# The partition maximum of two weight matrices moved from GpSimd to TensorE, with the first loads and all instruction orders listed anew

### What is the reference?

```python
def _w8a8_linear(x, w, b):          # q and out
    qx, sx = _dyn_quant(x)          # scale of each row: max|x| / 127
    qw, sw = _quant_weight(w)       # scale of each weight row
    y = jnp.einsum('bnc,oc->bno', qx, qw) * (sx * sw[:, 0])
    return y + b
...
q = _w8a8_linear(x, wq, bq);  k = cond @ wk.T + bk;  v = cond @ wv.T + bv
attn = softmax(q k^T / sqrt(32) + mask);  x1 = x + _w8a8_linear(attn v, wo, bo)
...
def quantize_global(w):
    absmax = jnp.max(jnp.abs(w))    # one number for the whole matrix
    q = jnp.clip(_round_ste(w * (Q / absmax)), -Q, Q)
    return (q, absmax)
...
X1_q, sX1 = quantize_rowwise(X1);  W1_q, sW1 = quantize_global(W1)
X2 = gelu(int8_matmul_dequant_bias(X1_q, W1_q.T, sX1, sW1, B1))
X2_q, sX2 = quantize_rowwise(X2);  W2_q, sW2 = quantize_global(W2)
out = int8_matmul_dequant_bias(X2_q, W2_q.T, sX2, sW2, B2)
```

### Which lines change?

The GpSimd unit is removed. In its place TensorE multiplies the column of 128 partial maxima by the identity, which lays it as a row into a PSUM bank; VectorE reduces the row to one number; TensorE multiplies that by a row of ones, which gives every partition the number in a PSUM bank; VectorE scales it from there. The two products are units of TensorE's list and take turns in the ring of two banks.

```diff
-            def prepare(which, step):                       # GpSimd
-                if step == 4:
-                    pool.wait_ge(w_max, 2 * which + 1)
-                    nc.gpsimd.partition_all_reduce(w_all[:, which:which + 1], w_rs[:, 8 + which:9 + which], P,
-                                                   bass.bass_isa.ReduceOp.max).then_inc(w_max, 1)
...
+            def w_max_unit(which, i):                       # TensorE
+                if i == 0:
+                    pe.wait_ge(w_max, which + 1)
+                    bank = ring_bank("w_max", which, 0)
+                    nc.tensor.matmul(bank[0:1, 0:P], w_rs[:, 8 + which:9 + which], ident[:], start=True, stop=True).then_inc(w_max_T, 1)
+                else:
+                    pe.wait_ge(w_max_row, which + 1)
+                    bank = ring_bank("w_max", which, 1)
+                    nc.tensor.matmul(bank[:, 0:1], ones[0:1, :], w_one[:, which:which + 1], start=True, stop=True).then_inc(w_max_all, 1)
...
+            def w_max_part(which, i):                       # VectorE
+                dve.wait_ge(w_max_T, which + 1)
+                nc.vector.tensor_reduce(w_one[:, which:which + 1], bank_of("w_max", which, 0)[0:1, 0:P], AX.X, ALU.max).then_inc(w_max_row, 1)
...
-                        dve.wait_ge(w_max, 2 * which + 2)
-                        nc.vector.tensor_scalar(col[:], w_all[:, which:which + 1], 1.0 / LEVELS, None, ALU.mult).then_inc(w_col, 1)
+                        dve.wait_ge(w_max_all, which + 1)
+                        nc.vector.tensor_scalar(col[:], bank_of("w_max", which, 1)[:, 0:1], 1.0 / LEVELS, None, ALU.mult).then_inc(w_col, 1)
...
-                        "w_T": (wqo_evac, bi + 1), "so": (so_ready, 1), "q": (q_mul, of + 1), "k": (k_s, 4 * of + bi + 1),
+                        "w_T": (wqo_evac, bi + 1), "so": (so_ready, 1), "w_max": (w_col if bi else w_max_row, of + 1), "q": (q_mul, of + 1), "k": (k_s, 4 * of + bi + 1),
```

The first transfers, which were written out ahead of SyncE's list, become units of it, and their order changes:

```diff
-            load_ctx(0, 0)
-            load_half(st_wk, wkT, 0, 0)
-            load_ctx(0, 1)
-            load_half(st_wk, wkT, 0, 1)
-            sp.dma_start(x_in[:], x[0]).then_inc(x_in_s, 16)
-            sp.dma_start(bq_col[:], bq).then_inc(bqk_in, 16)
-            sp.dma_start(bk_col[:], bk).then_inc(bqk_in, 16)
-            load_rows(st_wq, wq, w_in[2])
-            load_half(st_wv, wvT, 2, 0)
-            load_half(st_wv, wvT, 2, 1)
-            load_rows(st_wo, wo, w_in[3])
...
+load_wq 0.0 load_wk 0.0 prepare 0.0 ctx_load 0.0 prepare 0.1 load_col 0.0 prepare 0.2 ctx_load 0.1 load_wk 0.1 x_load 0.0 prepare
+0.3 load_wo 0.0 load_wv 0.0 load_col 0.1 prepare 0.6 load_wv 0.1 w_load 0.0 ctx_load 1.0 1.1 w_load 0.1 x_load 1.0 xs_out 0.0
```

The lists of all five engines are new throughout. The heads of VectorE's and TensorE's lists, and the size of a warm unit:

```diff
-w_lo 0.0 split 0.0 w_lo 0.1 split 0.1 0.2 w_rows 0.0 0.1 0.2 split 0.3 x_norm 0.0 w_lo 0.2 0.3 w_rows 0.3 0.4 prepare 0.0 w_rows
-0.5 x_quant 0.0 prepare 0.1 0.2 0.3 0.4 0.5 0.6 q 0.0 x_norm 1.0 prepare 0.7 S 0.0 prepare 0.8 x_quant 1.0 S 0.1 0.2 0.3 prepare
+w_rows 0.0 0.1 split 0.0 0.1 0.2 w_lo 0.0 0.1 split 0.3 x_norm 0.0 w_rows 0.2 0.3 x_quant 0.0 w_lo 0.2 w_rows 0.4 w_lo 0.3 prepare
+0.0 x_norm 1.0 prepare 0.1 w_rows 0.5 prepare 0.2 q 0.0 prepare 0.3 S 0.0 prepare 0.4 S 0.1 0.2 x_quant 1.0 w_max 0.0 S 0.3
...
-warm 0.0 0.1 k 0.0 warm 0.2 v 0.0 0.1 warm 0.3 w_T 0.0 v 0.2 so 0.0 w_T 0.1 0.2 0.3 0.4 0.5 0.6 k 0.1 0.2 w_T 0.7 k 0.3 q 0.0 v
-1.0 S 0.0 v 1.1 k 1.0 v 1.2 S 0.1 T 0.0 0.1 k 1.1 1.2 T 0.2 0.3 S 0.2 T 0.4 PV 0.0 T 0.5 0.6 q 1.0 T 0.7 S 0.3 T 0.8 0.9 k 1.3 T
+warm 0.0 0.1 0.2 0.3 0.4 0.5 0.6 0.7 0.8 0.9 0.10 0.11 0.12 k 0.0 0.1 0.2 w_T 0.0 warm 0.13 w_T 0.1 0.2 warm 0.14 w_T 0.3 k 0.3 v
+0.0 0.1 0.2 q 0.0 w_T 0.4 warm 0.15 w_T 0.5 v 1.0 w_T 0.6 S 0.0 w_T 0.7 v 1.1 w_max 0.0 T 0.0 w_max 0.1 v 1.2 S 0.1 k 1.0 so 0.0 T
...
-WARM = 8
+WARM = 4
```

More of the change, by code:

```diff
@@ L43 @@
[L43 to L50, removed]
@@ new lines @@
+prepare 0.8 w_load 0.2 x_T 0.0 ctx_load 2.0 xs_in 0.0 w_load 0.3 mask_load 0.0 load_row 0.0 0.1 mask_load 1.0 xres_load 0.0
+ctx_load 2.1 load_row 0.2 xs_out 1.0 x_load 2.0 xs_in 1.0 ctx_load 3.0 x_T 1.0 ctx_load 3.1 prepare 0.10 0.12 1.0 1.1 x_load 3.0
+xs_out 2.0 x_T 2.0 prepare 1.2 r_move 0.0 xs_in 2.0 prepare 1.3 mask_load 2.0 prepare 1.6 ctx_load 4.0 4.1 prepare 1.8 r_move 1.0
+mask_load 3.0 xs_out 3.0 o_T 0.0 prepare 1.10 x_load 4.0 prepare 1.12 x_T 3.0 xs_in 3.0 y_T 0.0 ctx_load 5.0 xres_load 1.0 x_load
@@ new lines @@
+5.0 r_move 2.0 mask_load 4.0 h_T 0.0 x_T 4.0 xs_out 4.0 ctx_load 5.1 o_T 1.0 h_T 0.1 xs_in 4.0 xres_load 2.0 y_T 1.0 mask_load 5.0
+r_move 3.0 x_load 6.0 down 0.3 xs_out 5.0 xs_in 5.0 x_T 5.0 ctx_load 6.0 h_T 1.0 1.1 ctx_load 6.1 o_T 2.0 y_T 2.0 ctx_load 7.0
+down 1.3 mask_load 6.0 ctx_load 7.1 r_move 4.0 xs_out 6.0 x_load 7.0 xs_in 6.0 xres_load 3.0 o_T 3.0 x_T 6.0 h_T 2.0 2.1 y_T 3.0
+xres_load 4.0 down 2.3 ctx_load 8.0 r_move 5.0 xs_out 7.0 xs_in 7.0 x_load 8.0 x_T 7.0 mask_load 7.0 o_T 4.0 ctx_load 8.1 h_T 3.0
@@ new lines @@
+3.1 ctx_load 9.0 y_T 4.0 xres_load 5.0 r_move 6.0 xs_out 8.0 xs_in 8.0 x_load 9.0 ctx_load 9.1 o_T 5.0 down 3.3 h_T 4.0 4.1
+xres_load 6.0 mask_load 8.0 y_T 5.0 x_T 8.0 ctx_load 10.0 x_load 10.0 xs_out 9.0 r_move 7.0 down 4.3 mask_load 9.0 ctx_load 10.1
+xs_in 9.0 o_T 6.0 h_T 5.0 5.1 xres_load 7.0 y_T 6.0 x_T 9.0 ctx_load 11.0 11.1 h_T 6.0 mask_load 10.0 r_move 8.0 h_T 6.1 x_load
+11.0 xs_out 10.0 xs_in 10.0 x_T 10.0 ctx_load 12.0 x_load 12.0 ctx_load 12.1 r_move 9.0 mask_load 11.0 o_T 7.0 down 5.3 xs_out
@@ new lines @@
+11.0 ctx_load 13.0 xs_in 11.0 x_T 11.0 down 6.3 y_T 7.0 xs_out 12.0 x_load 13.0 mask_load 12.0 xs_in 12.0 x_T 12.0 r_move 10.0
+xres_load 8.0 h_T 7.0 o_T 8.0 h_T 7.1 ctx_load 13.1 xres_load 9.0 y_T 8.0 ctx_load 14.0 r_move 11.0 ctx_load 14.1 down 7.3 h_T 8.0
+o_T 9.0 h_T 8.1 x_load 14.0 xs_out 13.0 xs_in 13.0 x_T 13.0 xres_load 10.0 ctx_load 15.0 y_T 9.0 ctx_load 15.1 mask_load 13.0
+r_move 12.0 o_T 10.0 down 8.3 x_load 15.0 xs_out 14.0 h_T 9.0 mask_load 14.0 h_T 9.1 xs_in 14.0 y_T 10.0 x_T 14.0 xres_load 11.0
@@ new lines @@
+split 5.1 5.2 5.3 6.0 y_norm 2.0 split 6.1 y_quant 1.0 split 6.2 x_norm 6.0 q 5.0 split 6.3 x_quant 6.0 residual 3.0 split 7.0 7.1
+y_norm 3.0 y_quant 2.0 residual 4.0 split 7.2 x_norm 7.0 split 7.3 y_quant 3.0 q 6.0 x_quant 7.0 split 8.0 8.1 y_norm 4.0 x_norm
+8.0 q 7.0 residual 5.0 x_quant 8.0 split 8.2 8.3 y_quant 4.0 x_norm 9.0 y_norm 5.0 split 9.0 residual 6.0 split 9.1 y_quant 5.0 q
+8.0 split 9.2 x_quant 9.0 split 9.3 y_norm 6.0 x_norm 10.0 residual 7.0 split 10.0 10.1 y_quant 6.0 split 10.2 10.3 q 9.0 split
@@ new lines @@
+11.0 11.1 x_quant 10.0 q 10.0 x_norm 11.0 split 11.2 11.3 12.0 x_quant 11.0 split 12.1 y_norm 7.0 x_norm 12.0 split 12.2 12.3 q
+11.0 x_quant 12.0 residual 8.0 split 13.0 y_norm 8.0 split 13.1 13.2 y_quant 7.0 8.0 split 13.3 residual 9.0 q 12.0 split 14.0
+14.1 x_norm 13.0 x_quant 13.0 split 14.2 y_norm 9.0 residual 10.0 y_quant 9.0 split 14.3 x_norm 14.0 q 13.0 split 15.0 15.1 15.2
+y_norm 10.0 x_quant 14.0 split 15.3 y_quant 10.0 q 14.0 x_norm 15.0 residual 11.0 x_quant 15.0 y_norm 11.0 y_quant 11.0 residual
@@ L72 @@
+12.0 q 15.0 y_norm 12.0 y_quant 12.0 residual 13.0 y_quant 13.0
 """
 ACT_UNITS = """
[L74 to L77, removed]
@@ new lines @@
+T 1.6 S 1.9 1.10 T 1.7 1.8 k 2.2 T 1.9 S 1.11 1.12 T 1.10 S 1.13 1.14 T 1.11 PV 1.1 T 1.12 S 1.15 T 1.13 1.14 1.15 PV 1.2 1.3 v
+3.0 S 2.0 split 4.0 S 2.1 2.2 2.3 k 2.3 T 2.0 v 3.1 T 2.1 2.2 S 2.4 T 2.3 split 4.1 S 2.5 split 4.2 S 2.6 2.7 T 2.4 v 3.2 S 2.8
+split 4.3 T 2.5 2.6 k 3.0 T 2.7 k 3.1 S 2.9 2.10 T 2.8 S 2.11 T 2.9 PV 2.0 S 2.12 2.13 T 2.10 gelu 0.0 0.1 T 2.11 gelu 0.2 0.3 T
+2.12 PV 2.1 S 2.14 2.15 T 2.13 2.14 k 3.2 T 2.15 S 3.0 PV 2.2 v 4.0 PV 2.3 v 4.1 h_quant 0.0 S 3.1 T 3.0 k 3.3 S 3.2 3.3 k 4.0 S
@@ new lines @@
+3.4 T 3.1 split 5.0 T 3.2 split 5.1 k 4.1 S 3.5 3.6 3.7 T 3.3 S 3.8 T 3.4 3.5 split 5.2 S 3.9 T 3.6 S 3.10 v 4.2 PV 3.0 T 3.7 S
+3.11 T 3.8 S 3.12 split 5.3 T 3.9 S 3.13 3.14 PV 3.1 S 3.15 T 3.10 gelu 1.0 T 3.11 k 4.2 gelu 1.1 T 3.12 3.13 3.14 gelu 1.2 1.3 T
+3.15 k 4.3 PV 3.2 3.3 h_quant 1.0 split 6.0 S 4.0 4.1 4.2 v 5.0 T 4.0 S 4.3 v 5.1 T 4.1 v 5.2 split 6.1 S 4.4 4.5 T 4.2 4.3 4.4 S
+4.6 T 4.5 S 4.7 4.8 4.9 4.10 split 6.2 T 4.6 4.7 S 4.11 k 5.0 PV 4.0 4.1 S 4.12 split 6.3 S 4.13 T 4.8 k 5.1 T 4.9 S 4.14 4.15 T
@@ new lines @@
+4.10 4.11 gelu 2.0 2.1 T 4.12 gelu 2.2 T 4.13 gelu 2.3 T 4.14 4.15 PV 4.2 k 5.2 PV 4.3 k 5.3 split 7.0 7.1 v 6.0 S 5.0 5.1 5.2 v
+6.1 k 6.0 h_quant 2.0 S 5.3 T 5.0 k 6.1 S 5.4 5.5 T 5.1 split 7.2 S 5.6 T 5.2 5.3 S 5.7 T 5.4 5.5 v 6.2 S 5.8 T 5.6 5.7 split 7.3
+S 5.9 5.10 5.11 T 5.8 PV 5.0 S 5.12 k 6.2 T 5.9 S 5.13 5.14 T 5.10 5.11 PV 5.1 T 5.12 S 5.15 gelu 3.0 3.1 T 5.13 gelu 3.2 T 5.14
+gelu 3.3 T 5.15 k 6.3 PV 5.2 v 7.0 PV 5.3 h_quant 3.0 split 8.0 8.1 k 7.0 v 7.1 S 6.0 6.1 6.2 T 6.0 v 7.2 S 6.3 T 6.1 6.2 S 6.4
@@ new lines @@
+6.5 k 7.1 T 6.3 6.4 6.5 S 6.6 6.7 split 8.2 T 6.6 6.7 S 6.8 6.9 6.10 6.11 PV 6.0 S 6.12 6.13 6.14 T 6.8 6.9 S 6.15 T 6.10 6.11
```

(67 more changed lines are left out.)

206 lines of the change are left out of this document (61 added, 145 removed).

### Where does the old version spend its time?

How to read it: one execution, slowest core, us unless ns; L and a number is a source line. 1 busy time by engine, 2 the same in 40 slices (tenths; PEclk the granted TensorE clock), 3 DMA queues, 4 the chain that set the end, 5 groups by cost and what they waited for, 6 DMA issues and landing times.

```text
span 697.9 us, 14934 instructions
## 1 busy us (share of the span) xinstructions
PE 639.8 (92%) x5168; PEld 475.6 (68%) x5168; DVE 475.1 (68%) x1173; ACT 462.5 (66%) x1158; POOL 219.0 (31%) x457
## 2 busy tenths in 40 slices
PE   2773996989999999999899999989999999999989
...
PEclk8896998999999999999999999999999999999999
...
GB/s 307 273 92 58 65 263 129 157 157 19 84 24 98 94 75 27 58 105 23 132 10 113 79 66 23 71 75 33 59 97 67 79 49 61 40 58 41 39 38 23
DMA packets 80586, 58.67 MB, mean 84 GB/s; under 512 B 57984, under 2 KB 67968, under 8 KB 79872
## 3 DMA queue, kind: packets, MB, share of 16 engines
...
## 4 chain that ended last, share of the span: by engine, by line
PE 72%; DVE 9%; DMA 9%; issue 5%; POOL 2%; ACT 2%; SPq 1%; DVEq 0%; POOLq 0%
PE ps_ring L1054 30%; PE ps_t L1088 11%; PE ps_ring L1160 7%; PE ps_s L1081 6%; PE ps_ring L1173 6%; PE ps_t L1100 5%; DMA rs_in<-row_sum 3%; PE ps_s L1149 3%; DMA oqT<-o_q 2%; PE ps_ring L1122 2%; PE ps_ring L1047 2%; DMA hT<-h_q 1%; DMA h<-in_wq 1%; DMA q_dram<-cols 1%; DVE cols L838 1%
## 5 line engine op out<-in xcount | busy, mean ns | idle before, releaser
L716 ACT ACTIVATE probs<-probs,neg_max 112x375 f32<-112x375 f32 x256 | 153.6, 602 | 42.7 <-DVE neg_max L867 42.1
L867 DVE CUSTOM_DVE_ANT_0 probs<-ps_s,mask_in 112x375 f32<-112x375 f32 x256 | 129.3, 545 | 60.0 <-PE ps_s L1081 51.8
L726 ACT ACTIVATE pT<-ps_t 125x336 f32<-125x336 f32 x256 | 110.2, 446 | 66.9 <-PE ps_t L1088 63.9
L1088 PEld LDWEIGHTS ps_t<-ident,probs 112*125 112x125 f32 x768 | 108.4, 189 | 40.2 <-issue 21.2
L1088 PE MATMUL ps_t<-ident,probs 112*125 112x112 f32 x768 | 120.5, 279 | 3.3 <-ACT pT L726 1.5
L1054 PE MATMUL ps_ring<-ctx_hi,wk_hi 128*128 128x376 f32 x256 | 91.9, 359 | 12.8 <-DVE ctx_lo L956 11.9
L1054 PE MATMUL ps_ring<-wv_hi,ctx_hi 128*125 128x512 f32 x192 | 80.5, 419 | 16.9 <-POOL ctx_lo L635 10.4
L1054 PE MATMUL ps_ring<-ctx_lo,wk_hi 128*128 128x376 f32 x256 | 86.8, 339 | 0.0
L1054 PE MATMUL ps_ring<-ctx_hi,wk_lo 128*128 128x376 f32 x256 | 86.8, 339 | 0.0
L635 POOL TENSOR_TENSOR ctx_lo<-ctx_in,ctx_hi 128x376 fp32r<-128x376 f32 x60 | 59.5, 997 | 74.3 <-ACT ctx_hi L694 52.8
L1054 PE MATMUL ps_ring<-wv_lo,ctx_hi 128*125 128x512 f32 x192 | 76.5, 398 | 0.0
(11 more groups left out here) (127 smaller groups left out, 1072.8 us busy)
## 6 DMA issues: line engine op xcount, KB each, us to landing
...
```

The costliest lines, as they stand in the source:

```text
L716: nc.scalar.activation(probs[:, hd % SP_RING, :], probs[:, hd % SP_RING, :], ACT.Exp, scale=-1.0, bias=neg_max[:, b % 2, hd:hd + 1], accum ...
L726: nc.scalar.activation(pT[0:LR, hd % PT_RING, :], att_bank("T", b, hd)[0:LR, 0:LC * N], ACT.Copy).then_inc(pT_s, 1)
L867: nc.vector.tensor_tensor_reduce(out=probs[:, hd % SP_RING, :], in0=ps_s[hd % HG][0:N, 0:L], in1=mask_in[:, b % 2, :], scale=-1.0, scalar= ...
L1088: last = nc.tensor.transpose(bank[0:LR, lc * N:(lc + 1) * N], probs[:, hd % SP_RING, lc * LR:(lc + 1) * LR], ident[0:N, 0:N])
```

### How long did it take before?

| what | before |
|---|---|
| time, median of 3 | 703.0 us (701.41 to 705.25) |
| profiled execution: its own time | 699.67 us |
| profiled execution: span | 697.9 us |
| granted TensorE clock, mean | 0.973 |
| TensorE busy | 639.8 us, 92% |
| VectorE busy | 475.1 us, 68% |
| ScalarE busy | 462.5 us, 66% |
| GpSimd busy | 219.0 us, 31% |
| chain that ended last: PE, DVE, DMA, issue | 72%, 9%, 9%, 5% |

### What happened to the run time?

Change in run time: -2.9%.

The changed kernel takes 683.48 us (median of 4, 680.34 to 690.86) where the kernel before takes 702.3 us (median of 4, 701.41 to 705.25). The ratio is 0.971, with a 95% interval of 0.965 to 0.977. Ratios are taken over the fast executions of both kernels, without the one of 690.86 us here, so they can differ a little from the quotient of two medians. Timed a second time it took 677.18 us beside 695.45 us for the kernel before: ratio 0.976 (0.970 to 0.981).

A forecast was written before the change was run, and what follows sets the result against it. TensorE was taken as the limit behind the prologue, so its stalls in the first 140 us make the sum: 703.0 - 9 - 4 - 3 = 687 us, between 678 and 697 us.

The forecast's parts named there:

- TensorE limits, so what it loses early is carried to the end: Behind the prologue TensorE is busy 504.19 of 520 us, so its stalls in the first 140 us make the sum.
- It is not the collective that costs, but the time around it: On GpSimd, the first collective lasts 0.38 us, but GpSimd stands 9.14 us ahead of it and 7.02 us behind.
- 9 us for the first collective and 4 us for the second: Gain from TensorE's 10.39 us wait for second-batch low parts, and from 5.8 us idle between 100 and 120 us.
- About 1 us for the pair of products: Estimated cost of the two products replacing one collective, with the row reduction and the waits.
- 3 us for the earlier start: At the start, loading wq first and warming TensorE up longer gains 3 us; first k product was at 18.96 us.
- Zero for the new orders: Steady part: new orders could give or take about 3 us either way with TensorE 97% busy; counted as zero.
- The way to the other side: Two 8 us TensorE waits for VectorE's last maxima, plus 3 us from orders: 706 us; slower by over 0.5%: 0.04.

### Why was the prediction right?

The main cause of the gain is that TensorE no longer waits for work that stood behind GpSimd's collective. With the two products put in its place and nothing else changed, the kernel went from 697.83 to 684.86 us in one timing, 13.0 us, ratio 0.981 (0.978 to 0.983); the whole change has 0.971 and, timed again, 0.976. The new loads and lists are a second cause, which overlaps with the first: with all of them in place and the collective kept, the kernel took 688.56 us, 9.3 us less than 697.83 us.

- **TensorE limits, so what it loses early is carried to the end: held for the collectives, not for the start.** With the products alone the fourth batch's transpose was issued 13.0 us earlier (134.79 instead of 147.83 us), and in the same two traces the end came 17.5 us earlier; the medians differ by 13.0 us. But the earlier start added to the products was 4.2 us ahead at the fourth batch, 1.1 us at the tenth and 0.1 us at the thirteenth.
- **It is not the collective that costs, but the time around it: held, with one reading too large.** The instruction is 0.38 us; around the first one GpSimd was idle 9.14 us before and 7.02 us after. Of the 9.14 us, though, the first 3.4 us wait for VectorE, which finished the collective's input at 49.94 us. Put into the changed kernel with a result that nobody used, the collectives moved the ratio from 0.976 to 0.982, about 4.8 us, though the intervals (0.970 to 0.981 and 0.979 to 0.986) overlap. The Trainium skill, in GPSIMD Engine Reference, section 2.1 Instruction dispatch, says that the first call of a freshly loaded routine pays an instruction-memory load of about 6 us, the wait for the input left out, that shows as no instruction. The traces agree: from the arrival of its input to its start each of seven collectives took 3.3 to 8.8 us, 6.1 us on average. What matters as much here comes behind: another 6.8 to 10.0 us ahead of the next ordinary instruction.
- **9 us for the first collective and 4 us for the second: the sum held, the split isn't settled.** With the products for W1 only, the gain was 7.4 us (695.45 to 688.08 us, interval 4.5 to 9.8 us), which leaves 5.6 us (13.0 - 7.4) for the second. The first was counted from TensorE's wait of 10.39 us; with the products the waiting product started at 57.26 instead of 65.08 us, 7.8 us earlier, because GpSimd then waited for the context, whose high part came at 54.19 us. At the second VectorE stood 9.15 us for the maximum and TensorE 5.83 us for the row maxima behind it.
- **What the waits do to TensorE's clock: left out of these two terms.** Behind each of the two waits the granted clock was at its lower level: 0.53 from 66 to 70 us and 0.50 from 119.8 to 124.3 us, with TensorE busy all but 0.04 us of it. With the products alone it was 1.00 in both. An estimate from these rows, less a dip to 0.66 at 54 to 58 us that the kernel with the products has of its own, is 3 to 5 of the 13.0 us. So the sum of 13 us was right while the terms behind it were the waits alone, each taken a little below its length; that is partly luck.
- **About 1 us for the pair of products: held for the chain itself.** From the first product to the scale it is 1.23 and 1.56 us in the changed kernel. But the pair has to wait for its turn in TensorE's order: with the products alone VectorE stood 4.54 and 1.27 us for the second pair.
- **3 us for the earlier start: too much, as far as the time shows.** The first k product came 3.3 us earlier (15.67 instead of 18.96 us). But with the start added to the products the kernel gained only 1.4 us (684.86 to 683.47 us), within the intervals.
- **Zero for the new orders: not settled, and it depends on the collective.** Products and start together give a ratio of 0.979, the whole change 0.976 and 0.971: up to 0.8%, some 5 us, may come from the rest of the lists, none of it beyond the intervals. With the collective kept, the lists and the start together gave 9.3 us: the new list of GpSimd puts the collective behind the second batch's low parts, and TensorE's waits for GpSimd's low parts, up to 140 us, fall from 10.4 to 1.6 us. How much of the 9.3 us that makes was not measured by itself.
- **The way to the other side, TensorE standing 8 us in its order for the last maximum: didn't come.** With the products alone the wait ahead of the first product was 1.12 us, and in the changed kernel it isn't in the list of waits at all, since the units stand behind the last maximum in the new lists.

The sum was 687 us and the time 683.48 us. The main term, 13 us for the two collectives, held as measured by itself. The two small ones were partly offset: the start was counted 1.6 us too high, the orders up to 5 us too low. And the sum treats as separate what isn't: in the changed kernel the collective costs 7 to 10.5 us, not 13, since with the new orders TensorE no longer waits 10.4 us for the low parts even with the collective in place.
